# Score products behind the value products in the second attention's pass over tiles

**Profiler page.** The page is one execution under the profiler, slowest core; times in us unless marked ns, Lnnn a source line. Parts: engine busy times, 40 slices in busy tenths (PEclk is TensorE's granted clock), DMA queues, the critical chain, the costliest instruction groups (busy, mean ns, idle before and its releaser), DMA issues.

```text
span 715.7 us, 12414 instructions
## 1 busy us (share of the span) xinstructions
PE 611.2 (85%) x4030; PEld 487.1 (68%) x4031; DVE 358.0 (50%) x830; ACT 233.2 (33%) x504; POOL 173.5 (24%) x249
## 2 busy tenths in 40 slices
PE   5888999977777687989889898874999999999991
PEld 4588999976666466868768777762565666666660
DVE  4766545533788666558669669545111111111113
ACT  2732223314565323442441442421222222222220
POOL 2100000004444144244264263233001110111010
PEclk9989999997899889999999999985999999999996
DMA  9499100015000000000000000414004444314005
GB/s 330 160 257 234 31 1 1 1 41 253 1 1 1 2 0 1 2 1 1 16 17 1 16 9 8 170 39 168 23 30 183 177 175 183 148 57 176 29 22 184
DMA packets 21167, 56.40 MB, mean 79 GB/s; under 512 B 3104, under 2 KB 16032, under 8 KB 19456
## 3 DMA queue, kind: packets, MB, share of 16 engines
q1 hardware_dynamic: 19440, 51.19, 21.5%
q0 software_dynamic: 1680, 4.60, 1.8%
HBM read 77.49 MB, written 14.07 MB: 128 GB/s over the span
## 4 chain that ended last, share of the span: by engine, by line
PE 59%; DVE 13%; POOL 10%; issue 8%; DMA 4%; ACT 4%; SPq 1%; DVEq 0%; POOLq 0%; ACTq 0%
PE p L373 12%; PE p L735 8%; PE psc L735 7%; PE p L751 7%; POOL R L1562 5%; PE psc L373 4%; DMA WM<-in_w_f_dram 3%; DVE R_halves L1368 2%; PE psc L612 2%; PE p L489 2%; PE p L744 2%; PE p L653 2%; PE p L387 1%; PE p L440 1%; DVE e_sb L1204 1%
## 5 line engine op out<-in xcount | busy, mean ns | idle before, releaser
L1431 DVE TENSOR_TENSOR R<-R,psc 128x448 f32<-128x448 f32 x40 | 24.9, 621 | 124.3 <-PE psc L735 124.3
L373 PE MATMUL p<-WM_halves,xT_halves 128*128 128x352 f32 (+1 forms) x224 | 72.9, 373 | 0.0
L735 PE MATMUL p<-WM,R 128*128 (+1 forms) x160 | 69.0, 554 | 1.8 <-DMA WM<-in_w_f_dram 1.1
L735 PE MATMUL psc<-WM,R 128*128 (+1 forms) x160 | 67.4, 545 | 0.0
L653 PE MATMUL p<-WM_halves,R_halves 128*128 128x256 f32 x384 | 49.9, 287 | 13.4 <-DVE R_halves L1368 13.4
L751 PE MATMUL p<-WM,R 128*128 x266 | 60.5, 379 | 0.0
L751 PEld LDWEIGHTS p<-WM,R 128*128 128x128 f32 x266 | 50.6, 190 | 12.9 <-issue 7.1
L653 PEld LDWEIGHTS p<-WM_halves,R_halves 128*128 128x128 f32 x384 | 47.1, 192 | 16.6 <-issue 16.6
L1562 POOL TENSOR_TENSOR R<-R 128x512 f32<-128x512 f32 x40 | 51.2, 1292 | 24.9 <-DVE R L1307 23.1
L1010 ACT COPY R<-p 128x384 f32<-128x384 f32 (+1 forms) x39 | 20.7, 530 | 108.4 <-PE p L744 108.4
L735 PEld LDWEIGHTS psc<-WM,R 128*128 128x128 f32 x160 | 30.9, 193 | 30.6 <-issue 30.6
(11 more groups left out here) (205 smaller groups left out, 1230.9 us busy)
## 6 DMA issues: line engine op xcount, KB each, us to landing
WM<-in_w_f_dram SPq DMA_DIRECT2D x21, 2688.0 KB, 10.5
slots<-cst SPq DMA_DIRECT2D x64, 128.5 KB, 6.2
WM<-in_w_qkv_dram SPq DMA_DIRECT2D x1, 3072.0 KB, 11.2
WM<-in_w_b_dram SPq DMA_DIRECT2D x1, 2816.0 KB, 11.9
R<-slots SPq DMA_DIRECT2D x21, 128.5 KB, 2.1
ctxs<-in_ctx_a_dram SPq DMA_DIRECT2D x8, 256.0 KB, 4.5
WM<-in_w_o_dram SPq DMA_DIRECT2D x1, 2048.0 KB, 15.6
WQ<-expert_out SPq DMA_DIRECT2D x8, 256.0 KB, 4.8
```

The lines of the kernel that those rows point to most:

```text
L373: mm = pe.matmul(out, half(a), half(b), start=(n == 0), stop=(n == len(terms) - 1))
L735: mm = pe.matmul(bank[2 * w + n][:, 0:HF], hsT[:, u, k * P:(k + 1) * P], WM[:, bass.ds(slot + o, HF)], start=(k == 0), stop=(k == KC - 1))
L1431: nc.vector.tensor_tensor(act_f[:, u, n * HF:(n + 1) * HF], silu_f[:, n, :], bank[2 + n][:, 0:HF], ALU.mult).then_inc(f_mul, 1)
```

**Starting point.**

| | before |
|---|---|
| time, median of 3 (lowest to highest) | 717.92 us (715.66 to 721.05) |
| profiled execution: time, span | 717.77 us, 715.7 us |
| PE busy | 611.2 us, 85% |
| DVE busy | 358.0 us, 50% |
| ACT busy | 233.2 us, 33% |
| POOL busy | 173.5 us, 24% |
| mean granted PE clock | 0.948 |
| chain that ended last, by engine | PE 59%, DVE 13%, POOL 10%, issue 8% |
| PE, DVE busy in one pass (357.00 to 384.70, 27.70 us) | 24.12 us, 20.52 us |

**Computes.**

```python
h = rmsnorm(x, ln_w)
q = (h @ wq).reshape(Bx, Sx, H, HD)          # H 16, HD 128
k = (h @ wk).reshape(Bx, Sx, KVH, HD)        # KVH 4
v = (h @ wv).reshape(Bx, Sx, KVH, HD)
q = apply_rope(q, cos, sin)
k = apply_rope(k, cos, sin)
...
scores = jnp.einsum('bqhd,bkhd->bhqk', q, k) / math.sqrt(HD)
scores = jnp.where(causal[None, None], scores, jnp.finfo(scores.dtype).min)
attn = jax.nn.softmax(scores, axis=-1)
o = jnp.einsum('bhqk,bkhd->bqhd', attn, v).reshape(Bx, Sx, H * HD)
x = o @ wo + residual
residual = x
h = rmsnorm(x, ff_ln_w)
logits = ht @ gate_w                          # ht: h as rows of tokens
top_vals, top_idx = jax.lax.top_k(logits, K)
gates = jax.nn.softmax(top_vals, axis=-1)
```

**Change tried.** On PE, the value products of tile t2 are issued ahead of the score products of tile t1 instead of behind the scores and the router's logits of tile t3. Within the value products, both pairs of heads now wait for both copies of the transposed weights; before, the first pair waited for the first copy only.

```diff
                 pe.wait_ge(d_vc, t + 1)
                 for g in range(2):
-                    pe.wait_ge(s_cA, 2 * t + g + 1)
+                    pe.wait_ge(s_cA, 2 * t + 2)
                     if g == 1:
                         after(pe, d_qc, turned)
...
                 if t3 >= 0:
                     e_turn(t3)
+                if attn:
+                    d_values(t2, min(5 * t1 + 5, 5 * NT))
                 if main:
                     d_scores(t1)
                 if t3 >= 0:
                     e_logits(t3)
                 if attn:
-                    d_values(t2, min(5 * t1 + 5, 5 * NT))
                     d_outs(t2, min(t1 + 1, NT), range(0, NH // 2))
```

**Effect.** The kernel now needs 2.9% more time.

| | before | after |
|---|---|---|
| time, median of 4 | 717.43 us (715.66 to 721.05) | 738.6 us (737.76 to 740.51) |
| ratio | | 1.0292, 95% interval 1.0247 to 1.0337 |
| profiled execution: time, span | 717.77 us, 715.7 us | 740.51 us, 738.4 us |
| mean granted PE clock | 0.948 | 0.923 |

A forecast was written before the change was run, and what follows sets the result against it. The prediction took a closed chain per tile (scores, router logits, DVE's routing and subtractions, softmax) to bound the second attention. Its terms, 9.2 - 1.2 + 2 = +10.0 us, gave 728 us, range 721.5 to 733.

The forecast's parts named there:

- The direction, and that the logits carry it: Second attention: scores and logits start 1.54 us later per pass, shifting all behind them; chance of slower by over 1% 0.76.
- What a late pass costs: Six passes with both scores and logits: each costs 1.54 us, as all behind the logits shifts; 9.2 us together.
- The sum: Whole kernel: 9.2 us for six passes, -1.2 us for the first, +2 us for the last, +10.0 us together.
- The clock as a mere push upward: PE's longer pause ahead of the output products may lower its clock and push the time up; no size given.
- First pass: First pass with values, no routing: DVE regains about its 1.18 us idle for the value products' eviction, -1.2 us.
- Last pass: Last pass, no scores, PE's clock low: 3.79 us of value products ahead of the logits, partly waited for anyway, +2 us.
- The other side: Subtractions wait for the values' evictions in every pass; seven gain 1.2 us each, about 710 us; faster by over 1% 0.04.

**Why the prediction was wrong.**

The main cause of the outcome: the router's logits now stand behind both the value and the score products, which makes the routing on DVE late; in a pass from the middle of the attention PE then idles 4.14 us instead of 2.50 ahead of the output products, its granted clock falls from 1.00 to 0.50, and the first 24 output products take 5.46 us instead of 3.11; they take about that in each of seven passes. With products that nobody reads put in that pause, the changed kernel went from 738.6 to 728.0 us. With the logits alone moved back ahead of the scores it took 707.8 us, against 717.6 before.

- *The direction, and that the logits carry it: right.* The forecast said that scores and logits come 1.54 us later per pass, and that this shifts routing, subtractions and softmax. Measured in that pass, the time from PE's turn (transpose) of the router's input to DVE's first routing operation grew by 1.39 us (4.17 to 5.56).
- *What a late pass costs: wrong, and the step that failed.* The sum took 6 x 1.54 = 9.2 us, as if all behind the logits only moved; the clock's fall in the longer pause stood in it at nothing. The six passes became 3.1 to 3.9 us longer, 20.6 us in all, read from the end of each pass's output products. That pass adds up so: +1.39 us up to the routing, -0.28 us from there to the output products, +2.01 us from the output products' start to the exponentials, +0.43 us to the end of the second half of the output products, and -0.18 us to the next router's turn: 3.37 us. The 2.01 us are the low clock: they reach the exponentials through the turn of the next input, which waits behind the output products on PE and which ACT copies ahead of the exponentials. In the old order, with no product moved, 1.4 us of DVE work that nobody reads ahead of the subtractions made five passes 2.8 to 3.5 us longer where their clock fell, and two passes 1.2 and 1.0 us where it did not.
- *The clock as a mere push upward: left out of the sum.* The forecast named a longer pause that may lower the clock, but gave it no price; the range ended at 733 us. The kernel with the pause filled gives the price. From one end of the output products to the next, its four passes with scores whose first 24 output products were back at 3.14 us are 28.06, 28.27, 28.42 and 27.72 us long, 2.4 to 2.6 us less than in the changed kernel, and 0.7 to 1.4 us more than in the kernel before. So the late logits without the clock cost about 1 us a pass, some 6 us in six passes, less than the 9.2 us of the sum. With the first and the last pass that makes some 5 us, and leaves about 16 of the 21 us to the clock. The medians give a little less: 10.4 us over the kernel before, of which the two passes with the clock still low cost 1.65 us each (30.12 and 29.88 us long, against 28.27 and 28.42), leave 7.1 us for the late logits and 21.2 - 7.1 = 14.1 us for the clock. Either split is worked out, not measured alone.
- *First pass: right. Last pass: nearly right in size, by luck.* Forecast -1.2 and +2 us. In the first pass with value products the subtractions began 1.26 us earlier, counted from ACT's last copy of the transposed weights, and the output products ended 1.06 us earlier. The last pass became 1.56 us longer, but not through the logits, whose reader on DVE began 5.69 us behind the end of the pass before it, against 5.68: its value products ran at the full clock after all (2.00 us, not 3.79). It was the output products that took 5.43 us in place of 3.28.
- *The other side* (each pass gains 1.2 us because the evictions of the values start sooner, 710 us) did not come, since the subtractions queue behind the routing. Moving the logits ahead of the scores did bring a time of that size, by another way: it makes the routing early.

The page "TensorE: Matmul & The Clock Gate" of the Trainium skill, section "What's actually happening", says that the low clock is the default and that activity lifts it. The traces agree: in the changed kernel the granted clock is 0.50 at the end of the pause, in which PE had nothing to do, and back at 1.00 for the second half of the output products, behind 5.46 us of products.

**What to carry to other kernels.**

When a reordering makes one engine's work later, look at what the engine that waits for it does meanwhile: a pause of PE that grows may cost the clock of the products behind it, so a delay can be paid twice. Put short products whose reader heads a long serial chain (here four small logit products) as early in PE's order as their inputs allow, and let the long ones that are needed later (here the scores) fill the pause. Where one engine's queue is in order, trace what stands behind a slowed product: here the softmax waited for a copy of the next tile's input and for the router's ranks, not for the slowed products themselves.

**What the runs showed of the hardware that was not expected.**

- The length of the pause alone does not tell whether the clock falls. In the kernel with the pause filled, a pause of 1.81 us was followed by a clock of 0.63 over the next 4.60 us in one pass and by 1.00 in another. A pause of 3.05 us was followed by output products of 5.43 us in the changed kernel's last pass, and of 3.11 us in the last pass of the kernel with the logits first. What else decides it was not tried.
- DVE's routing, a row of operations on up to 8 elements a partition and one on 256, took 3.56 us from MAX8 to the first subtraction in a pass of the kernel before (372.54 to 376.10) and 2.58 us with the logits first (340.84 to 343.42). In the slower one, the second of two comparisons of 128 x 8 took 0.75 us and the addition behind it on DVE 0.62 us (374.17 to 375.58), while POOL did its second indirect send and its own addition (373.83 to 375.55). With the logits first they took 0.23 and 0.17 us, during POOL's first indirect send (342.18 to 343.39). That the second send or POOL's addition is the cause was not tried. In these two passes the shorter routing is about 1 us of the 2.26 us by which the kernel with the logits first is shorter than the kernel before; the earlier logits are the rest.
